# Experts of a routed FFN: the last 64 weight rows multiplied on two halves of the array, and down weights in two-row packets

### What is the reference?

```python
xb = x[token_buf].reshape(E, CAP, H)                # 128 experts x 192 slots x 192
gu = jnp.einsum('ech,ehf->ecf', xb, W_gate_up)      # 192 x 192 by 192 x 928
g, u = jnp.split(gu, 2, axis=-1)                    # 464 gate and 464 up columns
inter = jax.nn.silu(g) * u
yb = jnp.einsum('eci,eih->ech', inter, W_down)      # 192 x 464 by 464 x 192
yb = yb * w_buf.reshape(E, CAP, 1)
routed = jnp.zeros((T, H), x.dtype).at[token_buf].add(yb.reshape(E * CAP, H))
```

### What does the change do?

The rest rows' weights are loaded with gate in partitions 0 to 63 and up in partitions 64 to 127. The weight tile then has gate high above gate low, but up low above up high. There are two token tiles of 128 rows: low above high (as before) and high above low. For each pair of a gate and an up chunk, four full matmuls each remain: high x high, high x low and low x high of the first 128 rows, and low x high + high x low of the rest rows. The rest rows' high x high product is a matmul of 64 rows for each: gate on partitions 0 to 63, up on partitions 64 to 127, one right after the other and into different banks of PSUM. ScalarE's and VectorE's operations on the rest weights fall into two of half the width each, and VectorE makes one more 64x192 low tile of the tokens. The zero padding goes. The down weights come as two adjacent rows per packet (1,536 bytes instead of 768), so a chunk now takes every second column of the up weights; the loads of the rest weights double in number and halve in width.

```diff
--- before.py
+++ after.py
@@ -1532,7 +1532,9 @@
     KIND, DEEP, LOOP, EVEN = EHID, 4, 8, 112
 
     w1 = sb("e_w1", [FIRST, DEEP, 2, KIND])
-    w2 = sb("e_w2", [REST, DEEP, 2, KIND])
+
+
+    w2 = sb("e_w2", [2 * REST, DEEP, KIND])
     wd = sb("e_wd", [ECHUNK, DEEP, ECHUNKS, DIM])
     xb = sb("e_xb", [HALF, LOOP, 2, XCOLS])
     w1h = sb("e_w1h", [FIRST, 2, 2, KIND], fp16)
@@ -1541,7 +1543,7 @@
     tokn = sb("e_tokn", [HALF, DEEP, 2], u32)
     x1h = sb("e_x1h", [FIRST, 2, CAP], fp16)
     x1l = sb("e_x1l", [FIRST, 2, CAP], fp16)
-    x2h = sb("e_x2h", [FIRST, 2, CAP], fp16)
+    x2hl = sb("e_x2hl", [2 * REST, 2, CAP], fp16)
     x2lh = sb("e_x2lh", [2 * REST, 2, CAP], fp16)
     act_g = sb("e_act", [ECHUNK, 2, 2, CAP])
     inter = sb("e_inter", [ECHUNK, 2, ECHUNKS, CAP])
@@ -1557,7 +1559,6 @@
     silu_sb, gate_sb = sem("silu_sb"), sem("gate_sb")
     y_ps, y_sb = sem("y_ps"), sem("y_sb")
     added = [sem(f"added{p}") for p in range(2)]
-    pad_set = sem("e_pad_set")
     carrier = sem("e_carrier")
     merged = sem("merged")
     BX, BG, BU, BY = 0, 1, 3, 5
@@ -1594,7 +1595,8 @@
         @block.sync
         def _(sp):
             rows = xdisp.rearrange("(e p t) c -> e p t c", t=2, p=HALF)
-            dn = Wd.rearrange("e (j p) d -> e p j d", p=ECHUNK)
+
+            dn = Wd.rearrange("e (m p j) d -> e p m (j d)", m=2, p=ECHUNK)
 
             def load_rows(e, b):
                 sp.dma_start(xb[:, b], rows[bass.ds(e, 1)].rearrange("e p t c -> (e p) t c")).then_inc(x_in[b], 16)
@@ -1602,12 +1604,13 @@
             def load_up(e, b):
                 up = Wgu[bass.ds(e, 1)].rearrange("e p (k f) -> (e p) k f", k=2)
                 sp.dma_start(w1[:, b], up[0:FIRST]).then_inc(w_in[b], 16)
-                sp.dma_start(w2[:, b], up[FIRST:DIM]).then_inc(w_in[b], 16)
+                for kind in range(2):
+                    sp.dma_start(w2[kind * REST:(kind + 1) * REST, b], up[FIRST:DIM, kind]).then_inc(w_in[b], 16)
 
             def load_down(e, b):
-                down = dn[bass.ds(e, 1)].rearrange("e p j d -> (e p) j d")
+                down = dn[bass.ds(e, 1)].rearrange("e p m f -> (e p) m f")
                 for some in (slice(0, EVEN), slice(EVEN, ECHUNK)):
-                    sp.dma_start(wd[some, b], down[some]).then_inc(d_in[b], 16)
+                    sp.dma_start(wd[some, b].rearrange("p (m j) d -> p m (j d)", m=2), down[some]).then_inc(d_in[b], 16)
 
             for e in range(DEEP - 1):
                 load_rows(e, e)
@@ -1653,13 +1656,17 @@
                 if m == 0:
                     pe.wait_ge(low_x, e + 1)
                 need(pe, gate_sb, 2 * (e - 1) + m + 1)
-                for kind, bank in enumerate((BG + m, BU + m)):
-                    for j in range(2):
-                        c = slice((2 * m + j) * ECHUNK, (2 * m + j + 1) * ECHUNK)
-                        ins = product(PS[0:ECHUNK, bank, j * CAP:(j + 1) * CAP],
-                                      [(w1h[:, p, kind, c], x1h[:, p]), (w1h[:, p, kind, c], x1l[:, p]),
-                                       (w1l[:, p, kind, c], x1h[:, p]),
-                                       (w2hl[:, p, kind, c], x2h[:, p]), (w2hl[:, p, kind, c], x2lh[:, p])])
+                for j in range(2):
+                    c = slice(2 * m * ECHUNK + j, 2 * (m + 1) * ECHUNK, 2)
+                    gate, up_ = (PS[0:ECHUNK, bank, j * CAP:(j + 1) * CAP] for bank in (BG + m, BU + m))
+                    for kind, dst in enumerate((gate, up_)):
+                        for n, (l, r) in enumerate(((w1h[:, p, kind, c], x1h[:, p]), (w1h[:, p, kind, c], x1l[:, p]),
+                                                    (w1l[:, p, kind, c], x1h[:, p]),
+                                                    (w2hl[:, p, kind, c], (x2lh, x2hl)[kind][:, p]))):
+                            mm(dst, l, r, start=(n == 0), stop=False)
+
+                    mm(gate, w2hl[0:REST, p, 0, c], x2hl[0:REST, p], start=False, stop=True)
+                    ins = mm(up_, w2hl[REST:2 * REST, p, 1, c], x2lh[REST:2 * REST, p], start=False, stop=True)
                 ins.then_inc(up_ps, 1)
 
             def down(e, q, b):
@@ -1674,7 +1681,6 @@
                                  start=(j == 0), stop=(j == ECHUNKS - 1))
                 ins.then_inc(y_ps, 1)
 
-            pe.wait_ge(pad_set, 1)
             turn_slots(0, 0, 0)
 
             def step(e, q, b):
@@ -1696,14 +1702,18 @@
             def high_up(q, b, m):
                 p, d = b % 2, b % DEEP
                 if m == 0:
-                    act.wait_ge(w_in[d], 32 * uses(q, b))
+                    act.wait_ge(w_in[d], 48 * uses(q, b))
                 copy(pair(w1h, p, m), pair(w1, d, m), SPLIT)
-                copy(pair(w2hl[0:REST], p, m), pair(w2, d, m), SPLIT).then_inc(high_w[m], 1)
+                cols = slice(2 * m * ECHUNK, 2 * (m + 1) * ECHUNK)
+                for kind in range(2):
+                    rows = slice(kind * REST, (kind + 1) * REST)
+                    ins = copy(w2hl[rows, p, kind, cols], w2[rows, d, cols], SPLIT)
+                ins.then_inc(high_w[m], 1)
 
             def high_rows(e, p):
                 act.wait_ge(xt_ps, e + 1)
                 copy(x1h[:, p], PS[0:FIRST, BX, 0:CAP])
-                copy(x2h[0:REST, p], PS[0:REST, BX, CAP:2 * CAP])
+                copy(x2hl[0:REST, p], PS[0:REST, BX, CAP:2 * CAP])
                 copy(x2lh[REST:2 * REST, p], PS[0:REST, BX, CAP:2 * CAP]).then_inc(high_x, 1)
 
             def silu(e, m):
@@ -1735,13 +1745,18 @@
                 p, d = b % 2, b % DEEP
                 dve.wait_ge(high_w[m], e + 1)
                 V.scalar_tensor_tensor(pair(w1l, p, m), pair(w1, d, m), SPLIT, pair(w1h, p, m), ALU.mult, ALU.subtract)
-                V.scalar_tensor_tensor(pair(w2hl[REST:2 * REST], p, m), pair(w2, d, m), SPLIT,
-                                       pair(w2hl[0:REST], p, m), ALU.mult, ALU.subtract).then_inc(low_w[m], 1)
+                cols = slice(2 * m * ECHUNK, 2 * (m + 1) * ECHUNK)
+                for kind in range(2):
+                    rows, other = (slice(k * REST, (k + 1) * REST) for k in (kind, 1 - kind))
+                    ins = V.scalar_tensor_tensor(w2hl[other, p, kind, cols], w2[rows, d, cols], SPLIT,
+                                                 w2hl[rows, p, kind, cols], ALU.mult, ALU.subtract)
+                ins.then_inc(low_w[m], 1)
 
             def low_rows(e, p):
                 dve.wait_ge(high_x, e + 1)
                 V.tensor_tensor(x1l[:, p], PS[0:FIRST, BX, 0:CAP], x1h[:, p], ALU.subtract)
-                V.tensor_tensor(x2lh[0:REST, p], PS[0:REST, BX, CAP:2 * CAP], x2h[0:REST, p], ALU.subtract
+                V.tensor_tensor(x2lh[0:REST, p], PS[0:REST, BX, CAP:2 * CAP], x2hl[0:REST, p], ALU.subtract)
+                V.tensor_tensor(x2hl[REST:2 * REST, p], PS[0:REST, BX, CAP:2 * CAP], x2hl[0:REST, p], ALU.subtract
                                 ).then_inc(low_x, 1)
 
             def gate(e, p, m):
@@ -1763,7 +1778,6 @@
                                        1.0 / SPLIT, weight.broadcast_to([HALF, 2, DIM]), ALU.mult, ALU.mult
                                        ).then_inc(y_sb, 1)
 
-            V.memset(x2h[REST:FIRST], 0.0).then_inc(pad_set, 1)
             low_rows(0, 0)
             low_up(0, 0, 0)
 
```

### What does the profiler show before the change?

One profiled execution on the slowest core, in us unless ns is written; L12 is line 12 of the kernel. 1 busy time (PEld: TensorE's weight loads), 2 busy tenths in 40 slices (PEclk: granted clock), 3 DMA queues, 4 the chain that ended last, 5 costly groups with the idle time before them and its releaser, 6 DMA issues. The chain is left out here.

```text
span 3268.2 us, 86188 instructions
## 1 busy us (share of the span) xinstructions
PE 3054.1 (93%) x30520; PEld 2832.7 (87%) x30520; DVE 2423.3 (74%) x6450; ACT 1810.0 (55%) x4696; POOL 1452.7 (44%) x1407
## 2 busy tenths in 40 slices
PE   5999499999999999999999999999879999999992
PEld 4999388888888888888888888888779999999992
DVE  4666478888888888888887887887656777777771
ACT  2666355555555555555565555565345555555551
POOL 2333234544544544544544544454434444444441
PEclk9999699999999999999999999999989999999996
DMA  8668851100000000000000000000089999999986
GB/s 188 165 180 234 256 179 38 26 19 15 18 17 13 16 16 12 16 15 11 14 15 12 12 14 11 11 13 9 9 185 201 221 219 221 218 223 221 225 213 126
DMA packets 228474, 312.80 MB, mean 96 GB/s; under 512 B 70966, under 2 KB 170139, under 8 KB 223682
## 3 DMA queue, kind: packets, MB, share of 16 engines
q1 hardware_dynamic: 154018, 272.51, 35.3%
q0 software_dynamic: 74384, 39.33, 6.4%
HBM read 231.22 MB, written 186.24 MB: 128 GB/s over the span
## 5 line engine op out<-in xcount | busy, mean ns | idle before, releaser
L775 POOL DMA_INDIRECT xdisp<-xrow,slot x768 | 753.8, 982 | 246.8 <-issue 226.9
L999 PE MATMUL PS<-k_wsd,inter 116*99 116x192 f32 x2048 | 377.5, 328 | 0.1
L1673 PE MATMUL PS<-e_wd,e_inter 116*96 116x192 f32 x2048 | 354.3, 326 | 0.5 <-DVE e_inter L1751 0.5
L1673 PEld LDWEIGHTS PS<-e_wd,e_inter 116*96 116x96 f32 x2048 | 322.8, 163 | 0.9 <-DVE e_inter L1751 0.8
L999 PEld LDWEIGHTS PS<-k_wsd,inter 116*99 116x99 f32 x2048 | 320.8, 166 | 0.7 <-DVE inter L1432 0.3
L1795 POOL DMA_INDIRECT out_h<-e_yb,e_tokn x128 | 193.6, 1513 | 227.1 <-issue 123.9
L1795 POOL DMA_INDIRECT out<-e_yb,e_tokn x128 | 194.4, 1519 | 219.6 <-DVE e_yb L1762 81.5
L1711 ACT ACTIVATE e_act<-PS 116x384 f32<-116x384 f32 x256 | 122.9, 480 | 296.5 <-PE PS L1639 296.3
L1182 ACT ACTIVATE tanh<-PS 116x198 f32<-116x198 f32 x512 | 171.5, 335 | 189.0 <-PE PS L803 189.0
L1639 PE MATMUL PS<-e_x1h,e_w1h 128*116 128x192 f16 x1024 | 254.3, 248 | 8.2 <-DVE e_w2hl L1738 8.2
L803 PE MATMUL PS<-f_x1h,k_ws1h 128*116 128x198 f16 x1024 | 257.9, 252 | 3.0 <-DVE inter L1432 1.9
(11 more groups left out here) (253 smaller groups left out, 9120.4 us busy)
## 6 DMA issues: line engine op xcount, KB each, us to landing
e_w<-in_L_ffn_W_gate_up SPq DMA_DIRECT2D x128, 464.0 KB, 5.1
e_wd<-in_L_ffn_W_down SPq DMA_DIRECT2D x128, 336.0 KB
ximg<-in_x SPq DMA_DIRECT2D x24, 1568.0 KB
e_xb<-xdisp SPq DMA_DIRECT2D x128, 240.8 KB, 11.4
e_w<-in_L_ffn_W_gate_up SPq DMA_DIRECT2D x128, 232.0 KB, 9.7
xdisp<-empty SPq DMA_DIRECT2D x5, 3852.0 KB, 44.4
xdisp<-xrow,slot POOLq DMA_INDIRECT x768
xdisp<-zeros SPq DMA_DIRECT2D x1, 11556.0 KB, 47.2
```

Of the source, the lines that this page charges most:

```text
L775: nc.gpsimd.indirect_dma_start(xdisp[:, :], bass.IndirectOffsetOnAxis(slot[0:rows, p, tile, k:k + 1], 0), xrow[0:rows, p, tile, :], None, ...
L999: ins = mm(PS[0:ROWS, BF + 1, tile * DIM:(tile + 1) * DIM], cols(inter[:, j, :], tile), t["wsd"][:, j, :], start=(j == 0), stop=(j == SCHU ...
L1673: ins = mm(PS[0:HALF, BY, tile * DIM:(tile + 1) * DIM], inter[:, b % 2, j, s], wd[:, b % DEEP, j, :], start=(j == 0), stop=(j == ECHUNKS - 1))
```

### How long did it take before?

| what | value |
|---|---|
| median of 3 runs (lowest, highest) | 3293.27 us (3275.73, 3296.96) |
| profiled execution: time, span | 3269.91 us, 3268.2 us |
| busy over the span: PE, PEld, DVE, ACT, POOL | 93%, 87%, 74%, 55%, 44% |
| one expert, start of its first matmul to that of the next one's | 2700.11 to 2706.34: 6.23 us |
| VectorE's 64x192 subtraction (e_x2lh), mean | 340 ns |
| VectorE's 64x464 low half (e_w2hl), mean | 635 ns |

### What was expected?

TensorE, busy for all 200.00 us of the stretch, was taken to set the pace. Changes of the array's partition added 77 us, less a few microseconds in the first experts, for a forecast of 3365 us, range 3305 to 3400.

### Did it help?

The kernel now needs 2.6% more time.

The changed kernel takes 3365.84 us (median of 4 runs, 3363.2 to 3366.4) against 3285.16 us (4 runs, 3275.73 to 3296.96): ratio 1.0264, 95% interval 1.0235 to 1.0294. It is slower by 81 us.

The account below looks back on a forecast made before the run.

Parts of the forecast that it names:

- The sum of a visit: Array's partition change there and back per pair: 0.40 us instead of 0.25, +0.15 us, four times per expert, +77 us.
- The loads in the first experts: In the first experts, where loads hold TensorE up, a few microseconds of the added time vanish.
- Down packets: In steady state no engine waits for a weight load, so packet sizes should bring little.
- VectorE: Gains some 0.34 us for the extra subtraction, as much again for split operations, per 6.23 us; stays below TensorE.
- The way to the other side: Two 64-row halves need no emptying of the array: 42 us gained, 3251 us; chance of faster by over 1%: 0.16.

### Why was the prediction right, and which terms were mis-sized?

A visit here is the way of TensorE from 128-row matmuls to 64-row ones and back.

**The main cause.** Each pair of 64-row matmuls between 128-row ones costs TensorE more than running the two side by side saves. The kernel became 81 us slower, 3365.84 us against 3285.16 us, as a step of one expert takes 7.08 us against 6.24 us undisturbed before, on an engine that was already busy all the time. With the two half-height matmuls made full height and all else of the change kept, the kernel took 3256.63 us, 109 us less than the changed kernel's 3365.84 us. With nothing but a lone half-height matmul put into the old kernel, eight times per expert and in place of a full one, it took 3542.28 us, 265 us more than the 3277.06 us measured beside it. With the halves gathered so that the array is changed twice per expert and not four times, it took 3287.14 us.

The Trainium skill, TensorEngine Tiling (Array Packing), section Tiling Modes, under Key Properties, says that changing the tiling mode drains TensorE. The traces agree in so far as the next weight load, otherwise hidden under the running matmul, starts only 0.18 us after the last full start, on the way in, and 0.22 us after the halves' start, on the way out.

**The sum of a visit: the right mechanism, the size too small by some 30%.** The prediction took the price from the attention scores, which use four strips of 32 rows: 0.18 us in, 0.04 us for the second half, 0.18 us out, in all 0.40 us in place of 0.25, hence +0.15 us per pair and +77 us. Measured were 0.18 us in, the second half at once, 0.22 us out, and then 0.14 us instead of 0.083 to the full matmul after that, which the sum had put at nothing. So a pair costs +0.21 us, and a step (7.08 - 6.24) = +0.84 us instead of +0.60; times 127 that is 107 us.

Both could have been read in the kernel before. Its scores, the first four records, and the fp32 matmuls behind them with the full matmul that follows:

```profile
1523.60 0.43 PE L902 MATMUL PS<-kT,qT 32*99 32x198 f32 x4
...
1524.46 0.91 PE L803 MATMUL PS<-cur,k_wg 96*96 96x198 f32 x4
1525.20 0.25 PE L803 MATMUL PS<-f_x1h,k_ws1h 128*116 128x198 f16 x1
```

Four score records fit into 0.43 us where one takes up to 408 ns: the four strips start together, and the 0.04 us was a mean over four such groups. (The 16 score matmuls are 16 records, of 8 fp32 matmuls.) And the four fp32 records behind them take 1525.20 - 1524.46 = 0.74 us, where at the prediction's 0.165 us apiece they would take 0.66 us. In the trace the 0.08 us lie between the first record and the second: the same late second matmul as behind the halves.

**The loads in the first experts: the other term that was mis-sized.** The prediction let "a few microseconds" vanish where loads hold TensorE up. Between the first and the last start of the down product the profiled execution before takes 808.7 us, where 127 undisturbed steps take 792.5: 16 us more. Of these 4.7 us lie in its first step, 2.9 us of them in a wait for token rows, and 11 us in 15 steps between 2470 and 2580 us, where gate and up weights come late. In the changed kernel no step after the first down product is held up. Between these starts the two profiled executions differ by 899.4 - 808.7 = 90.7 us, which is 107 less 16. The changed one had lost another 6 us by its first down product: its first gate and up matmul starts 2.0 us later, and TensorE runs longer at 1.2 GHz behind that, with the first visits among its work. How the 6 us fall to these was not separated. Together this makes the 96 us between the profiled executions, 3366.40 and 3269.91 us.

**How near the forecast came is partly luck.** The medians differ by 81 us and not 96, as the profiled execution before is among the shortest of that kernel; the others range to 3300.57 us, while the runs of the changed kernel lie within 3.2 us. That the longer executions before are longer by more such holds fits, but no trace of one is there to show it. The forecast added 77 us for the visits, 30 too few, and took off about 5 us for the loads, at least 11 too few; and it started from a median of 3293.27 us, where 4 runs gave 3285.16 us. The first of these errors, and the 6 us that it left out, have the opposite sign of the other two, so the 3365 us came nearer than the terms deserve.

**Down packets: right for the steady state, a little too low for the whole.** The prediction held that they bring little because nothing waits for weights in the steady state. Alone in the old kernel they brought it from 3277.06 to 3262.22 us (ratio 0.9959, interval 0.9928 to 0.999). In the profiled executions the long steps, nearly all in the first 280 us of the experts, shrink by 8.4 us in all. Small, but a real gain, which the halves then buried.

**VectorE: right.** Its work rose by the extra subtraction and the split operations, from 154.05 / 200 x 6.24 = 4.81 us to 154.22 / 200 x 7.08 = 5.46 us per step, and stayed below TensorE. Even at a step of 6.24 us, with 175.42 us of work in 200, it held nothing up.

**The way to the other side** was that two halves need no emptying of the array, for 42 us gained. They overlap as that way assumes, starting within 0.01 us of each other, but TensorE pauses before and after two halves as it does with four strips, and even with a single half.

### What carries over to other kernels?

Count visits, not matmuls. With 192-column fp16 matmuls at 0.083 us apiece, going to half height and back costs 0.28 to 0.29 us beside the slots of what is done there: (7.08 - 6.24) / 4 + 0.083 with one pair per visit, (6.48 - 6.24) / 2 + 2 x 0.083 with two, and (8.45 - 6.24) / 8 with a lone half. A pair side by side saves one slot. As an estimate from these numbers, four pairs must be put side by side in one visit before it pays; no run had more than two. Filling a short matmul up to full height, with zeros as the old kernel did or with a harmless product (low x low), costs less than that: the changed kernel with its halves made full height in this way took 3256.63 us, 0.65% less than the kernel before.

### What did the runs show of the hardware that had not been expected?

A change of height reaches one matmul further than the switch, in all three kernels with halves. The weight load of the second matmul behind a change starts 0.05 us after the first matmul (2805.02 behind 2804.97), not together with it, and that second matmul 0.13 to 0.14 us after the first, not 0.083 us. This is so behind the way back to full height, and also behind the way in: with two pairs in one visit, the second pair's load starts at 2802.10 behind 2802.05, and the pair 0.13 us after the first. The way out then follows 0.18 us after the second pair instead of 0.22, so that the second pair still saves its slot in the step (6.48 us). How a third pair would follow was not measured.

Loading the rest weights into 128 partitions in two transfers of 116 KB, instead of 64 partitions in one of 232 KB, went with a much idler DMA at the same rate. These are the transfers from 2700 to 3100 us (queue, packets, MB, share; then the loads of token rows with KB each and median us to landing), first of the old kernel with nothing but the two-row down packets (3262.22 us), then of the changed kernel with its halves made full height (3256.63 us):

```profile
q1 hardware_dynamic: 37892, 84.76, 89.1%
...
e_xb<-xdisp SPq DMA_DIRECT2D x64, 240.8 KB, 14.6
```

```profile
q1 hardware_dynamic: 42851, 84.41, 76.8%
...
e_xb<-xdisp SPq DMA_DIRECT2D x65, 240.8 KB, 4.3
```

More packets and the same bytes took 76.8% instead of 89.1% of the engines' span, and token rows landed after 4.3 us instead of 14.6. The two kernels also differ in their split operations and in how the rest rows' products are formed; the loads alone were not tried, so which of it does this stays open.
